# Attention sum of a graph network: which queue issues a group's four value loads

## The chip, the cores and the metric

The kernel runs on one core of one Trainium2 chip. The metric is the device time of one execution in microseconds (us); less is better. The core has five engines with instruction streams of their own: TensorE (PE, matrix products), VectorE (DVE), ScalarE (ACT), GpSimd (POOL) and SyncE (SP), which has no arithmetic and here issues DMAs. ScalarE can issue DMAs too. The engines meet only through semaphores. Sixteen DMA engines move the data; the profile calls the instruction streams that issue to them SPq and ACTq.

## The reference

Four message-passing layers over a graph of 3125 nodes and 103125 edges, sorted by destination, each behind a normalisation and added to its input. The third (L2) is a graph transformer, and the change is in its weighted sum over the edges of a node:

```python
a = jnp.exp(a - amax[edge_dst])
a = a / (jax.ops.segment_sum(a, edge_dst, num_segments=n)[edge_dst] + 1e-12)
ns = jax.ops.segment_sum(vs * a[..., None], edge_dst, num_segments=n).reshape(n, H * H0)
nv = jax.ops.segment_sum(vv * a[..., None, None], edge_dst, num_segments=n).reshape(n, H * H1, 3)
```

Per edge there are 160 values (64 scalar, 96 vector) and 8 heads; the kernel sums value times weight, and the weights themselves, in 168 columns.

## The kernel before

Stages follow each other, with a barrier of all engines between them (`phase`): L0 and L1 by units, the message stage of L2 (which writes `values` to HBM), its softmax, then `attend_units`, `transformer_post`, and layer L3. The change is in `attend_units` alone (L1707 and after).

A tile is 128 edges (128 x 160 values in HBM, 80 KB). A unit is a tile together with a block of 32 nodes (`BLOCK`). Four streams of units (`STREAMS`) run side by side: group g is the unit g of each stream. There are 228 groups (`U.run`, here `n`). The tile number of each unit stands in `unit_tile` in SBUF, four neighbouring numbers per group. Since the numbers are data, an engine loads them into its registers (TENSOR_LOAD, L1734) and computes the HBM address from them.

Per group:

- **SP and ACT** load the values: SP tiles 0 and 1 of a group, ACT tiles 2 and 3 (`load`, `first` = 0 and 2). A load first waits for `p_ready`, that is until the products of the group four before are done, since there are four value buffers (`RUN` = 4, `att_V`). It then counts itself, reads two tile numbers in one TENSOR_LOAD, and issues two DMAs (L1736). SP also stores the running sum `att_acc` of each group to `partial` (L1744), after a wait for `acc_ready`. SP's loop body, over four groups, is load(g + 4), store(g), load(g + 5), store(g + 1) and so on. ACT has only its loads.
- **VectorE** (`products`): waits for the group's four transfers (`loaded[m]`, 64 counts), writes a 0/1 matrix `att_S` (L1772), copies the weights (L1775) and multiplies values by weights in two instructions (L1778) into `att_prod`. Then `gain` for the group before: adds PE's sum to `att_acc` (L1786). Products run one group ahead of the sum.
- **PE** multiplies `att_S` by `att_prod`, once per stream (L1811), into one of two PSUM banks, and waits for `att_acc` of the group before.

The order in each engine's stream is the order of the code; there is no scheduler.

Of the kernel before, what the change touches and what calls it, by code (L numbers as in the profile page):

```python
# [11 lines left out]
P = 128  # L12
# [51 lines left out]
@contextmanager  # L64
def phase(nc, names):

    with ExitStack() as stack:
        sems = {n: stack.enter_context(nc.semaphore(n)) for n in names}
        stack.enter_context(nc.allow_non_contiguous_dma(reason="small strided loads"))
        yield sems  # L70
        for s in sems.values():
            nc.gpsimd.sem_clear(s)
        nc.all_engine_barrier()  # L73
# [207 lines left out]
STREAMS = P // BLOCK  # L281
RUN = 4
# [1424 lines left out]
def attend_units(nc, T, D, S, U, values, scores, partial):  # L1707

    names = ["v_in0", "v_in1", "v_in2", "v_in3", "sums_out0", "sums_out1", "sums_out2", "sums_out3", "zero_ready", "s_ready", "p_ready", "agg_ready", "acc_ready"]
    with phase(nc, names) as s, ExitStack() as st:
        def sb(n, sh, dt=F32):
            return st.enter_context(nc.sbuf_tensor(f"att_{n}", sh, dt))
        loaded, stored = ([s[f"{n}{m}"] for m in range(RUN)] for n in ("v_in", "sums_out"))
        V = [sb(f"V{m}", [P, STREAMS, FEAT]) for m in range(RUN)]
        acc = [sb(f"acc{m}", [P, MSG2]) for m in range(RUN)]
        S1 = [sb(f"S{b}", [P, STREAMS, BLOCK]) for b in range(2)]  # L1720
        prod = [sb(f"prod{b}", [P, STREAMS, MSG2]) for b in range(2)]
        AGG = [T["bank"][4], T["bank"][5]]
        n = U.run

        def reached(engine, sem, value):

            if not isinstance(value, int) or value > 0:
                engine.wait_ge(sem, value)

        def load(engine, kind, g, m, first):  # L1730

            reached(engine, s["p_ready"], g - RUN + 1)
            engine.sem_inc(T["past"], 1)
            _, tiles = nc.values_load_multi_w_load_instructions(T["unit_tile"][0:1, bass.ds(g * STREAMS + first, 2)], engines=[kind], min_val=0, max_val=S.tiles - 1)  # L1734
            for j, t in enumerate(tiles):
                engine.dma_start(V[m][:, first + j, :], values[bass.ds(t * P, P), :]).then_inc(loaded[m], 16)  # L1736

        with nc.Block() as block:
            @block.sync
            def _(sp):  # L1740
                def store(g, i, m):
                    sp.wait_ge(s["acc_ready"], g + 1)
                    sp.sem_inc(T["past"], 1)
                    sp.dma_start(partial[bass.ds(g * P, P), :], acc[m][:, :]).then_inc(stored[m], 16)  # L1744
                for g in range(RUN):
                    load(sp, mybir.EngineType.SP, g, g, 0)
                with sp.Fori(0, n // RUN - 1) as i:
                    for m in range(RUN):
                        g = i * RUN + m
                        load(sp, mybir.EngineType.SP, g + RUN, m, 0)  # L1750
                        store(g, i, m)
                for g in range(n - RUN, n):
                    store(g, g // RUN, g % RUN)
                for m in range(RUN):
                    sp.wait_ge(stored[m], 16 * (n // RUN))

            @block.scalar
            def _(act):
                for g in range(RUN):
                    load(act, mybir.EngineType.Activation, g, g, 2)  # L1760
                with act.Fori(1, n // RUN) as i:
                    for m in range(RUN):
                        load(act, mybir.EngineType.Activation, i * RUN + m, m, 2)

            @block.vector
            def _(dve):
                def products(g, i, m):
                    b = m % 2
                    e = scores[:, :, bass.ds(g * STREAMS, STREAMS)].rearrange("p h j -> p j h")
                    dve.wait_ge(loaded[m], 16 * STREAMS * (i + 1))  # L1770
                    reached(dve, s["agg_ready"], STREAMS * (g - 1))
                    nc.vector.tensor_tensor(S1[b][:, :, :], T["column"][:, :].unsqueeze(1).to_broadcast([P, STREAMS, BLOCK]),  # L1772
                                            T["unit_dst"][:, bass.ds(g * STREAMS, STREAMS)].unsqueeze(2).to_broadcast([P, STREAMS, BLOCK]),
                                            ALU.is_equal).then_inc(s["s_ready"], 1)
                    nc.vector.tensor_copy(prod[b][:, :, FEAT:MSG2], e)  # L1775
                    for lo, hi in ((0, NS), (NS, FEAT)):
                        k = (hi - lo) // HEADS
                        ins = nc.vector.tensor_tensor(prod[b][:, :, lo:hi].rearrange("p j (h k) -> p j h k", k=k), V[m][:, :, lo:hi].rearrange("p j (h k) -> p j h k", k=k),  # L1778
                                                      e.unsqueeze(3).to_broadcast([P, STREAMS, HEADS, k]), ALU.mult)
                    ins.then_inc(s["p_ready"], 1)  # L1780

                def gain(g, i, m):
                    dve.wait_ge(s["agg_ready"], STREAMS * (g + 1))
                    reached(dve, stored[m], 16 * i)
                    reached(dve, s["acc_ready"], g)
                    nc.vector.scalar_tensor_tensor(acc[m][:, :], acc[(m - 1) % RUN][:, :], T["keep"][:, bass.ds(g, 1)], AGG[m % 2][:, 0:MSG2],  # L1786
                                                   ALU.mult, ALU.add).then_inc(s["acc_ready"], 1)
                nc.vector.memset(acc[RUN - 1][:, :], 0.0).then_inc(s["zero_ready"], 1)
                dve.wait_ge(s["zero_ready"], 1)
                products(0, 0, 0)  # L1790
                with dve.Fori(0, n // RUN - 1) as i:
                    for m in range(RUN):
                        g = i * RUN + m
                        products(g + 1, i + (m + 1) // RUN, (m + 1) % RUN)
                        gain(g, i, m)
                for g in range(n - RUN, n):
                    if g + 1 < n:
                        products(g + 1, (g + 1) // RUN, (g + 1) % RUN)
                    gain(g, g // RUN, g % RUN)

            @block.tensor
            def _(pe):
                with pe.Fori(0, n // 2) as i:
                    for b in range(2):
                        g = i * 2 + b
                        pe.wait_ge(s["s_ready"], g + 1)
                        pe.wait_ge(s["p_ready"], g + 1)
                        pe.wait_ge(s["acc_ready"], i * 2 + b)
                        for j in range(STREAMS):
                            rows = slice(j * BLOCK, (j + 1) * BLOCK)  # L1810
                            nc.tensor.matmul(AGG[b][rows, 0:MSG2], S1[b][:, j, :], prod[b][:, j, :], start=True, stop=True).then_inc(s["agg_ready"], 1)  # L1811
# [552 lines left out]
```

## Time and profile before

| | us |
|---|---|
| median of 3 runs | 10642.83 |
| lowest, highest | 10637.43, 10644.12 |
| the profiled execution | 10635.83 |
| its span, first to last instruction | 10634.1 |
| the stretch of the attention sum in it | 6612 to 7321 |

Durations in the rows come from the profiled execution. Times of a row are counted from the start of its span. The profile counts arithmetic as busy, but not register, semaphore and DMA-issuing instructions; those are seen by their line. A row of the order of time joins neighbouring instructions of one engine and kind. The granted clock is TensorE's, 1.00 for 2.4 GHz and 0.50 for 1.2 GHz.

### The profile page before, as it was taken

The numbers are of one execution on the slowest core, as the hardware profiler recorded it, in microseconds if no ns is written. First come the engines' busy times: TensorE is split into PE (matmuls) and PEld (weight loads), VectorE is DVE, ScalarE is ACT, GpSimd is POOL, SyncE is SP. The second block draws the span as 40 slices with busy tenths as digits, with TensorE's granted clock in tenths as the row PEclk, the third lists the DMA queues.
The fourth block names the chain that finished last, engine by engine and source line by source line (L and its number), as shares of the span: only waits on it lengthen the run. The fifth ranks groups of instructions, "written<-read, shape, count | busy, mean of one in ns | idle before, by whom it ended". The sixth has DMA issues, their size and how long they took to land. (4 is left out here: it accounts for less than half of the span.)

```text
span 10634.1 us, 191490 instructions
## 1 busy us (share of the span) xinstructions
PE 6400.7 (60%) x41678; PEld 4166.5 (39%) x41678; DVE 6692.3 (63%) x20438; ACT 3359.0 (32%) x11623; POOL 5893.0 (55%) x5392
## 2 busy tenths in 40 slices
PE   5766736777713777777777730223656666666664
PEld 2444424555511666666666630001322222222222
DVE  4777744666533888888888834444346666666664
ACT  1000011000000455555555520000135555555553
POOL 2777743777730566665656520001138888888883
PEclk6888866666655888888888865555557776777776
DMA  2555552444454333333333322444257878888786
GB/s 72 152 152 152 152 153 61 116 115 114 112 93 40 79 83 85 83 84 82 84 84 83 84 56 74 134 134 91 45 145 143 144 142 144 143 143 144 143 144 155
DMA packets 1104711, 1179.94 MB, mean 111 GB/s; under 512 B 336369, under 2 KB 940236, under 8 KB 1104278
## 3 DMA queue, kind: packets, MB, share of 16 engines
q0 software_dynamic: 341248, 645.24, 31.1%
q1 hardware_dynamic: 510934, 409.76, 13.7%
q10 hardware_dynamic: 252480, 124.41, 4.4%
q8 instruction: 15, 0.25, 0.0%
q14 instruction: 34, 0.28, 0.0%
HBM read 716.45 MB, written 465.60 MB: 111 GB/s over the span
## 5 line engine op out<-in xcount | busy, mean ns | idle before, releaser
L953 PE MATMUL psum<-L3e_prod,L3e_S 128*128 128x480 f32 x1616 | 1174.0, 849 | 926.2 <-ACT L3e_msg L915 888.5
L1261 POOL DMA_INDIRECT msg_Gs<-table_s,msg_mi x808 | 819.7, 1015 | 1166.6 <-DMA msg_y<-direction 980.4
L799 POOL DMA_INDIRECT agg<-L3e_msg,L3e_idx x808 | 1315.9, 1629 | 246.2 <-issue 218.8
L550 POOL DMA_INDIRECT L1u_G<-table_short,L1u_mi x912 | 899.7, 987 | 434.5 <-issue 256.0
L550 POOL DMA_INDIRECT L0u_G<-table_short,L0u_mi x912 | 899.6, 986 | 423.8 <-issue 239.5
L790 POOL DMA_INDIRECT L3e_G<-table,L3e_mi x808 | 798.5, 988 | 521.7 <-DVE L3e_mi L821 273.2
L1262 POOL DMA_INDIRECT msg_Gd<-table_d,msg_mi x808 | 840.1, 1040 | 273.6 <-issue 273.6
L953 PEld LDWEIGHTS psum<-L3e_prod,L3e_S 128*128 128x128 f32 x1616 | 385.5, 272 | 1420.8 <-issue 1294.6
L1537 PE MATMUL psum<-msg_wl,msg_RT 128*128 128x128 f32 (+1 forms) x4848 | 869.1, 328 | 60.2 <-ACT msg_RT L1438 56.7
L1537 PEld LDWEIGHTS psum<-msg_wl,msg_RT 128*128 128x128 f32 (+1 forms) x4848 | 803.0, 241 | 126.0 <-ACT msg_RT L1438 99.3
L915 ACT ACTIVATE L3e_msg<-psum 128x480 f32<-128x480 f32 x808 | 456.9, 566 | 1129.2 <-DMA agg<-L3e_msg,L3e_idx 1113.4
L909 ACT ACTIVATE L3e_Q<-L3e_G,L3e_sh 128x64 f32<-128x64 f32 x2424 | 657.3, 336 | 0.0
L1512 PE MATMUL psum<-ident,msg_xn 128*128 128x128 f32 x808 | 234.2, 387 | 589.3 <-DVE msg_xn L1297 585.7
L1858 POOL DMA_INDIRECT tp_part<-partial,last_row x100 | 99.9, 999 | 880.7 <-POOLq L73 717.9
L1526 PE MATMUL psum<-ident,msg_R 128*128 128x128 f32 (+1 forms) x2424 | 504.6, 326 | 72.2 <-DVE msg_R L1355 62.9
L662 PE MATMUL psum<-L0u_wB,L0u_hidT 64*128 64x224 f32 x1824 | 289.1, 441 | 346.6 <-DVE L0u_prod L588 332.3
L1811 PE MATMUL psum<-att_prod,att_S 128*32 128x168 f32 x1824 | 179.6, 484 | 528.4 <-DVE att_acc L1786 520.7
L662 PE MATMUL psum<-L1u_wB,L1u_hidT 64*128 64x192 f32 x1824 | 320.5, 489 | 283.3 <-DVE L1u_prod L590 275.6
L871 DVE TENSOR_TENSOR L3e_prod<-psum,L3e_Q 128x96 f32<-128x96 f32 x808 | 208.6, 258 | 432.7 <-ACT L3e_Q L910 272.5
L628 ACT ACTIVATE L0u_hidT<-psum 128x256 f32<-128x256 f32 x228 | 87.4, 383 | 1040.3 <-PE psum L654 1015.0
L628 ACT ACTIVATE L1u_hidT<-psum 128x256 f32<-128x256 f32 x228 | 87.4, 383 | 1014.2 <-PE psum L654 1008.4
L1526 PEld LDWEIGHTS psum<-ident,msg_R 128*128 128x128 f32 (+1 forms) x2424 | 328.0, 164 | 168.3 <-DVE msg_R L1355 151.4
(448 smaller groups left out, 16828.8 us busy)
## 6 DMA issues: line engine op xcount, KB each, us to landing
partial<-L0u_acc SPq DMA_DIRECT2D x228, 320.0 KB
values<-msg_V ACTq DMA_DIRECT2D x202, 320.0 KB
L3e_row<-in_src_row SPq DMA_DIRECT2D x202, 256.0 KB, 4.6
partial_count<-L1u_acc SPq DMA_DIRECT2D x228, 226.0 KB
att_V<-values ACTq DMA_DIRECT2D x456, 80.0 KB, 1.9
att_V<-values SPq DMA_DIRECT2D x456, 80.0 KB, 1.9
msg_at<-in_attr SPq DMA_DIRECT2D x202, 130.0 KB
L3e_at<-in_pair SPq DMA_DIRECT2D x202, 128.0 KB, 2.1
```

The costliest lines, as they stand in the source:

```text
L550: pool.indirect_dma_start(G[m][:, j, :], None, table, bass.IndirectOffsetOnAxis(mi[m][:, j:j + 1], 0)).then_inc(gathered[m], 16)
L662: nc.tensor.matmul(W2[b][:, 2 * h + q, 0:W], hidT[b][rows, q * P:(q + 1) * P], wB[rows, :], start=True, stop=True).then_inc(s["w_ready"], 1)
L790: pool.indirect_dma_start(G[b][:, t, :], None, table, bass.IndirectOffsetOnAxis(mi[b][:, t:t + 1], 0)).then_inc(gathered[b], 16)
L799: pool.indirect_dma_start(agg[t], bass.IndirectOffsetOnAxis(idx[b][:, t:t + 1], 0), msg[t][:, :], None, compute_op=ALU.add).then_inc(added ...
L909: nc.scalar.activation(q[:, B0 + NS * k:B0 + NS * (k + 1)], g[:, 0:NS], ACT.Copy, scale=e[:, k + 1:k + 2])
L915: nc.scalar.activation(msg[t][:, :], AGG[t % 2][:, 0:msg_w], ACT.Copy).then_inc(s["msg_ready"], 1)
L953: nc.tensor.matmul(AGG[t % 2][:, 0:msg_w], Sk[b][:, t, :], prod[t][:, :], start=True, stop=True).then_inc(s["agg_ready"], 1)
L1261: pool.indirect_dma_start(Gs[b][:, t, :], None, table_s, bass.IndirectOffsetOnAxis(mi[b][:, t:t + 1], 0)).then_inc(gathered[b], 16)
L1262: pool.indirect_dma_start(Gd[b][:, t, :], None, table_d, bass.IndirectOffsetOnAxis(mi[b][:, TG + t:TG + t + 1], 0)).then_inc(gathered[b], 16)
L1512: ins = nc.tensor.transpose(TB[:, t // 2 * P:(t // 2 + 1) * P], slots, T["ident"][:, :])
L1526: ins = nc.tensor.transpose(RB[q][0:n, k * P:(k + 1) * P], R[q][:, k * P:k * P + n], T["ident"][:, :])
L1537: ins = nc.tensor.matmul(UB[q][:, lo:hi], RT[q][0:n, k * P:(k + 1) * P], wl[0:n, k, :], start=(k != 1), stop=(k != 0))
```

## The change

One engine now issues all four loads of a group: SP for even groups, ACT for odd ones. The four tile numbers come in one TENSOR_LOAD. The waits, the buffers, the count that `loaded[m]` has to reach and the order of the stores stay. VectorE's and PE's streams stay as they are, one line number further down.

```diff
-        def load(engine, kind, g, m, first):
+        def load(engine, kind, g, m):
 
             reached(engine, s["p_ready"], g - RUN + 1)
             engine.sem_inc(T["past"], 1)
-            _, tiles = nc.values_load_multi_w_load_instructions(T["unit_tile"][0:1, bass.ds(g * STREAMS + first, 2)], engines=[kind], min_val=0, max_val=S.tiles - 1)
+            _, tiles = nc.values_load_multi_w_load_instructions(T["unit_tile"][0:1, bass.ds(g * STREAMS, STREAMS)], engines=[kind], min_val=0, max_val=S.tiles - 1)
             for j, t in enumerate(tiles):
-                engine.dma_start(V[m][:, first + j, :], values[bass.ds(t * P, P), :]).then_inc(loaded[m], 16)
+                engine.dma_start(V[m][:, j, :], values[bass.ds(t * P, P), :]).then_inc(loaded[m], 16)
...
-                for g in range(RUN):
-                    load(sp, mybir.EngineType.SP, g, g, 0)
+                for g in range(0, RUN, 2):
+                    load(sp, mybir.EngineType.SP, g, g)
                 with sp.Fori(0, n // RUN - 1) as i:
                     for m in range(RUN):
                         g = i * RUN + m
-                        load(sp, mybir.EngineType.SP, g + RUN, m, 0)
+                        if m % 2 == 0:
+                            load(sp, mybir.EngineType.SP, g + RUN, m)
                         store(g, i, m)
...
-                for g in range(RUN):
-                    load(act, mybir.EngineType.Activation, g, g, 2)
+                for g in range(1, RUN, 2):
+                    load(act, mybir.EngineType.Activation, g, g)
                 with act.Fori(1, n // RUN) as i:
-                    for m in range(RUN):
-                        load(act, mybir.EngineType.Activation, i * RUN + m, m, 2)
+                    for m in range(1, RUN, 2):
+                        load(act, mybir.EngineType.Activation, i * RUN + m, m)
```

The start of SP's loop body before: the wait for the products (L1734 ISA), the load of two tile numbers, their register steps (two per number), two transfers with an address step each, and the store of the sum (L1744); the REGISTER_ALU is an address for the next group.

```order
L1734 ISA
L1734 TENSOR_LOAD unit_tile
L1734 ISA x4
L1736 ISA
L1736 DMA att_V<-values 128x160
L1736 ISA
L1736 DMA att_V<-values 128x160
L1744 ISA
L1744 DMA partial<-att_acc 128x168
L1728 REGISTER_ALU
```

The same place now. Behind it follow the second store (of group g + 1) and then the load for group g + 6.

```order
L1734 ISA
L1734 TENSOR_LOAD unit_tile
L1734 ISA x8
L1736 ISA
L1736 DMA att_V<-values 128x160
L1736 ISA
L1736 DMA att_V<-values 128x160
L1736 ISA
L1736 DMA att_V<-values 128x160
L1736 ISA
L1736 DMA att_V<-values 128x160
L1744 ISA
```

One wait and one TENSOR_LOAD stand ahead of four transfers, where there stood one of each ahead of two; the number steps went from 4 to 8 per load.

The start of ACT's loop body before, with the same names:

```order
L1734 ISA
L1734 TENSOR_LOAD unit_tile
L1734 ISA x4
L1736 ISA
L1736 DMA att_V<-values 128x160
L1736 ISA
L1736 DMA att_V<-values 128x160
L1728 REGISTER_ALU
```

And now:

```order
L1734 ISA
L1734 TENSOR_LOAD unit_tile
L1734 ISA x8
L1736 ISA
L1736 DMA att_V<-values 128x160
L1736 ISA
L1736 DMA att_V<-values 128x160
L1736 ISA
L1736 DMA att_V<-values 128x160
L1736 ISA
L1736 DMA att_V<-values 128x160
```

ACT too has four transfers behind one TENSOR_LOAD, and no store between its loads.

## Rows read from the trace of the kernel before

**Rows 1.** Busy time by engine, attention sum; columns named in the row above.

```profile
core 0: us, PE busy (x) PEld busy (x) DVE busy (x) ACT busy (x) POOL busy (x), PEclk, DMA share, GB/s
6612.00:7321.00 709.00, 179.58 (x1824) 52.54 (x1824) 339.70 (x1141) 0.00 (x0) 0.00 (x0) 0.50 0.49 133
```

**Rows 2.** Groups of instructions, same stretch: busy us, mean ns | idle before <-releasers.

```profile
L1811 PE MATMUL psum<-att_prod,att_S 128*32 128x168 f32 x1824 | 179.6, 484 | 528.4 <-DVE att_acc L1786 520.7 <-DVE att_prod L1778 7.7
...
L1772 DVE TENSOR_TENSOR att_S<-column,unit_dst 128x128 f32<-128x128 f32 x228 | 66.6, 292 | 365.9 <-DMA att_V<-values 364.9 <-PE psum L1811 1.0
```

**Rows 3.** SP's instructions by line: duration ns min/median/max, first and last start.

```profile
L1734 SPq FUSED_REGOPS  x680: 60/152/180, 6613.4 to 7313.6; - x170
L1734 SPq SEQ_ASSERT  x456: 18/18/23, 6613.6 to 7313.8; - x152
L1734 SPq TENSOR_LOAD <-unit_tile x228: 473/558/684, 6612.6 to 7312.7; - x114
...
L1736 SPq FUSED_REGOPS  x456: 51/51/51, 6613.9 to 7314.4; - x152
L1736 SPq MOVE att_V<-values x456: 29/29/38, 6614.0 to 7314.5; - x152
L1736 SPq DMA_DIRECT2D att_V<-values x456: 332/333/357, 6614.1 to 7314.5; - x152
...
DMA to landing us min/median/max: 1.7/1.9/2.5
...
L1743 SPq EVENT_SEMAPHORE  x228: 17/17/17, 6624.4 to 7319.4; - x114
...
L1744 SPq DMA_DIRECT2D partial<-att_acc x228: 332/356/375, 6624.6 to 7319.4; - x114
L1744 SPq FUSED_REGOPS  x224: 46/46/46, 6624.5 to 7315.0; - x112
L1744 SPq MOVE partial<-att_acc x224: 29/29/29, 6624.6 to 7315.1; - x112
```

**Rows 4.** Order of time: start us, us from first start to last end, engine.

```profile
6902.57 0.86 SPq L1736 DMA_DIRECT2D att_V<-values  x2
...
6903.69 0.36 SPq L1744 DMA_DIRECT2D partial<-att_acc  x1
...
6903.93 0.79 PE L1811 MATMUL psum<-att_prod,att_S 128*32 128x168 f32 x8 [2.51 <-DVE att_acc L1786]
...
6905.55 0.87 SPq L1736 DMA_DIRECT2D att_V<-values  x2
...
6908.78 0.87 SPq L1736 DMA_DIRECT2D att_V<-values  x2
```

**Rows 5.** Waits of SP's queue, same stretch: us in total, times, longest.

```profile
SPq L1743 <- DVE att_acc L1786: 2.4, 2, 1.3
```

**Rows 6.** TENSOR_LOADs of the message passes, line L510, columns as in rows 3.

```profile
L510 ACTq TENSOR_LOAD <-unit_tile x456: 480/489/1018, 193.6 to 2891.9; - x152
L510 SPq TENSOR_LOAD <-unit_tile x456: 472/854/1237, 195.1 to 2892.6; - x152
```

**Rows 7.** Start of the attention sum: L1734 to 6622.1, then order of time.

```profile
L1734 SPq TENSOR_LOAD <-unit_tile x4: 476/480/684, 6612.6 to 6619.9; - x4
...
6614.10 10.27 SPq L1736 DMA_DIRECT2D att_V<-values  x10
```

**Rows 8.** End of the attention sum in order of time, VectorE.

```profile
7316.40 0.29 DVE L1772 TENSOR_TENSOR att_S<-column,unit_dst 128x128 f32<-128x128 f32 x1 [1.26 <-DMA att_V<-values]
...
7317.51 0.38 DVE L1786 SCALAR_TENSOR_TENSOR att_acc<-att_acc,keep,psum 128x168 f32<-128x168 f32 x1
...
7318.94 0.39 DVE L1786 SCALAR_TENSOR_TENSOR att_acc<-att_acc,keep,psum 128x168 f32<-128x168 f32 x1 [1.05 <-PE psum L1811]
```

**Rows 9.** L1016, last stage: durations, then its size in the DMA issues.

```profile
L1016 SPq DMA_DIRECT2D L3post_part<-agg x20: 373/476/3884, 10479.4 to 10583.7; - x20
...
L3post_part<-agg SPq DMA_DIRECT2D x20, 1200.0 KB
```

## The prediction

> **What bounds the kernel now.** I first read the row of the stretch in which the attention sum runs [rows 1]: 6612 to 7321 us of the span, 6.7% of it, with the VectorE (DVE) busy for 339.7 of 709 us and TensorE (PE) for 179.6, ScalarE (ACT) and GpSimd at nothing and the 16 DMA engines at a share of 0.49. No engine is full. The chain of work that ended last lies in later stages and says nothing here, so I read the groups of instructions in that stretch and what ended their idle time [rows 2]: the first VectorE instruction of a group (att_S, L1772) waited 364.9 us in 227 waits for the DMA that brings att_V, 1.6 us in each of the 228 groups. PE's 520.7 us of waiting are for att_acc, so for VectorE, which waited for the DMA: one cause.
>
> Why do the values come late? A group's four transfers land 1.9 us after their issue (median; longest 2.5) [rows 3], and four buffers let a load start three groups ahead, so latency is not it. The order of time [rows 4] shows SP's queue in an even beat: two value loads, one store, and again, with starts of the load pairs at 6902.57, 6905.55 and 6908.78. From SP's first value transfer of the stage at 6614.1 to its last at 7314.5 [rows 3] there are 227 steps, 3.085 us each. In the waits of SP's queue stand only 2.4 us, 2 times, on att_acc [rows 5]. SP therefore never stops for anything in the loop. It issues for 3.085 us per group, and VectorE waits for it.
>
> What fills the beat [rows 3, 4]? One load is a wait with its count (0.017), the address (the short FUSED_REGOPS, 0.060), the TENSOR_LOAD of two tile numbers (0.558), per tile number a FUSED_REGOPS and an assert (0.152 + 0.018), and per transfer 0.051 + 0.029 + 0.333. One store is 0.017 + 0.046 + 0.029 + 0.356. Sum: 0.635 + 0.340 + 0.826 + 0.448 = 2.249 us in 17 instructions. The beat from 6902.57 to 6905.55 has no turn of the loop in it and is 2.98 us; the rest, 0.73 us over 17 instructions, is 0.043 us between one instruction and the next. The mean of 3.085 is longer by the loop's turn and the scatter of the TENSOR_LOAD (0.473 to 0.684).
>
> **The change on SP.** Per two groups SP had two loads of two tiles and two stores. Now it has one load of four tiles and two stores. The order ahead shows it: tile number steps and transfers are as many as before (4 and 4 per two groups), and loop and address steps are as many per loop body. What goes, once per two groups, is one wait with its count, one address step and one TENSOR_LOAD: 0.017 + 0.060 + 0.558 + 3 x 0.043 = 0.764 us. There are 114 such pairs: 87.1 us, all of it on the path, since SP never waited.
>
> **The TENSOR_LOAD of four.** The trace has only loads of two. Ends for the price of two more values: nothing, and as much again as the whole instruction, 0.558 us. A third point: SP's same instruction in the message stages (L510) has a median of 0.854 us while ACT's there has 0.489 [rows 6], so its time depends on traffic, which means that it waits for a memory. With no store yet in the queue it took 0.48 at the stage's start [rows 7]. I take a fixed part like the dearest register instruction, 0.152 us, and the rest of the shortest, 0.473 - 0.152 = 0.321 us, as trips for two values [rows 3]. Two more values then cost 0.32 us. I take this because it lies between the ends, and because the nearest row, the shortest load of two, leaves no more than that once an instruction's own cost is off. Net per pair: 0.764 - 0.321 = 0.443; times 114, 50.5 us.
>
> The Trainium skill has two statements on this, and they pull apart. "Runtime: NRT & Kernel Launch", section Instruction fetch mechanics, has such register loads at about 200 ns a register even in bulk; two more would be an estimated 0.4 us, and the saving 114 x 0.36 = 41 us. No row here shows it for a load of four; 0.473 for two would agree. "DMA: Bandwidth & Descriptors", section Latency and other measured facts, gives a floor of about 600 ns, which several values share; by that the saving is the whole 87 us. The row of 0.473 is under that floor, so the trace differs there.
>
> **What lies beside.** ACT issued half of every load, now all of every odd one: also four transfers per two groups, and it loses the same 114 heads and has no store. By SP's durations it needs at most 5.73 - 2 x (0.448 + 4 x 0.043) = 4.5 us per pair, where SP needs 6.17 - 0.443 = 5.73. It stays hidden by 1.2 us a pair. VectorE is busy 339.7 / 228 = 1.49 us per group [rows 1], 3.0 per pair, some 3.2 with its own pauses; PE's block of eight takes 0.79 us [rows 4]. Both are under 5.73, so VectorE still waits, now mostly ahead of even groups. DMA moves the same bytes in less time: 0.49 x 3.085 / 2.86 = 0.53, room enough. TensorE's granted clock is 0.50, the 1.2 GHz level, over this stretch [rows 1] and does not set its end.
>
> **New waits on SP.** Two stores now stand between loads, and a store waits for att_acc of its group. When SP has issued load g+4 and comes to store(g+1), it needs the sum of g+1, which follows the products of g+2, whose load SP ended 5.73 us before. Landing 1.9, products and sum 1.5: about 3.4 us, with a pause 3.6. Margin over 2 us, and 0.6 more for the first store. If landing took over 4 us, SP would wait, and the next load queues behind it; the longest in the trace is 2.5 [rows 3]. At the start SP has two loads of four, about 8 us, before load(4) asks for the products of group 0. Their last transfer is issued some 3.6 us after the start (1.5 to the first one now, two more tile numbers 0.5, three steps of a transfer 1.6), lands 1.9 later and is worked off in 1.4: 6.9 us. No wait, or well below 1 us once.
>
> **The tail.** Before, the last transfer is issued at 7314.5; VectorE takes up group 227 at 7316.40, and the last sum starts at 7318.94 [rows 8]. Now SP's last load is group 226, and 227 (ACT's) is there already. After the last landing come two product rounds in place of one: one round more, 1.6 us (7316.40 to 7317.51 + 0.38 is 1.49 from att_S to the end of the sum, and some 0.1 to the next). SP's stores are behind by then and hide in that time.
>
> **Sum.** 50.5 - 1.6 = 48.9 us. The profiled execution took 10635.8 us (span 10634.1), so 10586.9; the median of the runs is 7.0 above the profiled one, which gives 10593.9, rounded 10594 (-0.46%).
>
> **Rivals.**
> A. One trip for all four: the TENSOR_LOAD of four costs 0.558. Saving 87.1 - 1.6 = 85.5 us: 10557. For it: ACT's and SP's quiet loads are all but constant (0.48 to 0.49). Against: nothing shows that the second value was free.
> B. The load of four costs double, 1.116 us (or 0.85 and a longer queue of stores ahead of it). Net 0.206 x 114 - 1.6 = 21.9 us: 10621, on the edge of what can be told. For it: L510's 0.854 shows that trips get dearer with traffic. Against: then the instruction would have no fixed part at all.
> C. Slower. SP's queue takes four transfers in a row less well than two and a store. If only two may be under way, the third waits for the first to land: 1.9 - 2 x 0.536 = 0.83 us per pair. (0.536 is 0.051 + 0.029 + 0.333 and three gaps, one transfer's step.) Then 114 x (0.83 - 0.443) + 1.6 = 46 us more: 10689. It decides from 0.443 us per pair, 0.11 us per issue. For it: in the last stage, issues of node sums (L1016) took 0.476 median and 3.9 at most [rows 9], so an issue can be held up. Against: those are far larger (1200 KB each against 80), and here SP's start shows ten value transfers in a row, no store between, issued within 10.27 us [rows 7], while the longest of 456 took 0.357 [rows 3].
> D. The change has no effect, because VectorE needs the time for something else that the profile puts down to DMA: within 0.2%, about 10640.
>
> **How the numbers follow.** Forecast 0.50, A 0.30, B 0.14, C 0.04, D 0.02. A measurement of this kernel can tell about 0.2%, 21 us, so faster means under 10621.5. Faster: 0.50 + 0.30 + half of B 0.07 = 0.87. Same: 0.07 + 0.02 = 0.09. Slower: 0.04. The range runs from A, with 7 us for a run's scatter, to B with 4: 10550 to 10625; C and D are out, and some of A and B.
>
> **What would show it.** In the profile after: 114 TENSOR_LOADs on L1734 in each of the two queues, not 228, their median on SP near 0.88 us (forecast), 0.56 (A) or 1.12 (B); SP's value transfers still at 0.333; the stretch of the attention sum near 660 us (A 623, B 687); VectorE's wait for att_V near 316 us, in about half as many long waits; SP's own waits still at the tail alone. I am wrong if SP shows waits inside the loop, if an issue grows by 0.1 us, or if other stages move by more than a few us.

## The result and the profile after

| | before | after |
|---|---|---|
| median of the runs, us | 10643.48 (4 runs, 10637.43 to 10648.75) | 10524.20 (4 runs, 10514.62 to 10532.27) |
| the profiled execution, us | 10635.83 | 10514.62 |
| its span | 10634.1 | 10512.9 |
| ratio, 95% interval | | 0.9888 (0.9871 to 0.9905) |

The kernel became 119 us faster, 1.1%; the forecast was 49 us, and the lower end of the range 93. Most of it lies in one place. The stretch from the first TENSOR_LOAD of the attention sum to the issue of its last store was 7319.4 - 6612.6 = 706.8 us [rows 3] and is now 7208.5 - 6609.4 = 599.1 us: 107.7 us less. The row of the busy times over that stretch, columns as in [rows 1]:

```profile
6609.00:7211.00 602.00, 179.60 (x1824) 52.53 (x1824) 339.92 (x1141) 0.00 (x0) 0.00 (x0) 0.50 0.58 157
```

VectorE and PE did the same work in the same time (339.9 and 179.6 us); it only stands closer together. TensorE's granted clock is still the 1.2 GHz level. The 16 DMA engines went from a share of 0.49 to 0.58. The groups of instructions and what ended the idle time before them, as in [rows 2]:

```profile
L1812 PE MATMUL psum<-att_prod,att_S 128*32 128x168 f32 x1824 | 179.6, 484 | 420.6 <-DVE att_acc L1787 411.4 <-DVE att_prod L1779 9.3
...
L1773 DVE TENSOR_TENSOR att_S<-column,unit_dst 128x128 f32<-128x128 f32 x228 | 65.7, 288 | 244.1 <-DMA att_V<-values 242.0 <-PE psum L1812 2.1
```

The wait for the values fell from 364.9 to 242.0 us (in 112 waits, so ahead of every second group, where there were 227). The instructions of the two queues by line, as in [rows 3]:

```profile
L1734 SPq FUSED_REGOPS  x568: 60/147/180, 6610.0 to 7199.9; - x190
L1734 SPq SEQ_ASSERT  x456: 18/18/23, 6610.2 to 7200.1; - x152
L1734 SPq TENSOR_LOAD <-unit_tile x114: 295/360/527, 6609.4 to 7198.8; - x114
L1734 ACTq TENSOR_LOAD <-unit_tile x114: 305/308/537, 6609.4 to 7196.3; - x114
...
L1736 SPq DMA_DIRECT2D att_V<-values x456: 332/333/363, 6611.2 to 7202.0; - x152
...
DMA to landing us min/median/max: 1.7/2.0/3.2
...
L1744 SPq DMA_DIRECT2D partial<-att_acc x228: 332/351/365, 6621.2 to 7208.5; - x114
```

Here is the surprise. A TENSOR_LOAD of four numbers takes 0.360 us on SP, where one of two took 0.558, and 0.308 on ACT. Twice the numbers cost a third less. The transfers are issued in 0.333 us as before, and landing went from 1.9 to 2.0 us.

The order of time in the middle of the stage, for SP and the first VectorE instruction of each group, shows the new beat:

```profile
6900.51 0.29 DVE L1773 TENSOR_TENSOR att_S<-column,unit_dst 128x128 f32<-128x128 f32 x1 [2.11 <-DMA att_V<-values]
...
6901.91 0.28 DVE L1773 TENSOR_TENSOR att_S<-column,unit_dst 128x128 f32<-128x128 f32 x1
...
6902.11 1.96 SPq L1736 DMA_DIRECT2D att_V<-values  x4
...
6904.34 1.05 SPq L1744 DMA_DIRECT2D partial<-att_acc  x2
...
6905.72 0.29 DVE L1773 TENSOR_TENSOR att_S<-column,unit_dst 128x128 f32<-128x128 f32 x1 [2.19 <-DMA att_V<-values]
...
6907.30 1.95 SPq L1736 DMA_DIRECT2D att_V<-values  x4
```

SP issues four transfers, two stores, and four transfers again, 5.2 us apart. VectorE waits 2.1 us ahead of SP's group and not at all ahead of ACT's. In the waits of SP's queue over the whole stretch the sums are met 3 times, at the stage's end:

```profile
SPq L1743 <- DVE att_acc L1787: 3.4, 3, 1.4
```

So SP still never stops in the loop, and still sets the pace. From its first value transfer at 6611.2 to its last at 7202.0 a pair of groups takes 5.23 us, where it took 6.17.

The other 13.5 us of the two spans' difference lie in stages whose code the change does not touch: 3.2 ahead of the attention sum, 9 in the stage behind it (`transformer_post`) and the rest in the last layer. The busy times of `transformer_post`, before, after, and in the experiment `eight` below, which is slower than both kernels in the attention sum:

```profile
7323.00:7687.00 364.00, 206.96 (x525) 110.61 (x525) 131.94 (x235) 61.32 (x200) 99.90 (x100) 0.51 0.24 27
```

```profile
7212.00:7567.00 355.00, 197.85 (x525) 104.52 (x525) 132.02 (x235) 61.40 (x200) 99.92 (x100) 0.55 0.24 27
```

```profile
7351.00:7715.00 364.00, 206.95 (x525) 110.52 (x525) 132.01 (x235) 61.04 (x200) 99.93 (x100) 0.51 0.23 27
```

The stage is 9 us shorter where TensorE's mean granted clock was 0.55 instead of 0.51 over it. That does not follow the length of the attention sum: over the ten traced kernels of this document the stage took 355 to 365 us at a mean clock of 0.55 to 0.51, and it was short (356 and 357 us) in `counts` and `split_four` too, whose attention sums are 89 and 185 us longer than the changed kernel's. So I do not count it as the change's.

### The profile page after: what moved, and what is told of

Same layout as the page of the kernel before. It is cut to its first block and busy times, and to the rows that moved or that the text cites. A ratio compares the mean times of both kernels' runs of the same rounds, so it can differ in the third digit from the quotient of the medians.

```text
span 10512.9 us, 190698 instructions
## 1 busy us (share of the span) xinstructions
PE 6380.6 (61%) x41678; PEld 4166.7 (40%) x41678; DVE 6699.7 (64%) x20438; ACT 3359.6 (32%) x11623; POOL 5882.3 (56%) x5392
## 5 line engine op out<-in xcount | busy, mean ns | idle before, releaser
L1812 PE MATMUL psum<-att_prod,att_S 128*32 128x168 f32 x1824 | 179.6, 484 | 420.6 <-DVE att_acc L1787 411.4
```

## The experiments

All times of a stretch below are from the first TENSOR_LOAD of the attention sum to the issue of its last store; 706.8 us before, 599.1 us after.

### Only whole groups: `whole_twos`

```diff
-            _, tiles = nc.values_load_multi_w_load_instructions(T["unit_tile"][0:1, bass.ds(g * STREAMS, STREAMS)], engines=[kind], min_val=0, max_val=S.tiles - 1)
+            tiles = []
+            for first in (0, 2):
+                _, two = nc.values_load_multi_w_load_instructions(T["unit_tile"][0:1, bass.ds(g * STREAMS + first, 2)], engines=[kind], min_val=0, max_val=S.tiles - 1)
+                tiles += two
```

> The changed kernel, but each load reads its four tile numbers in two TENSOR_LOADs of two (SP even groups, ACT odd, as in the change). Only the merging of the number loads is undone. Theory W (a TENSOR_LOAD of four costs less than one of two, by its count alone): the loads of two cost 0.49 on ACT and 0.48 to 0.56 on SP again; SP's pair of groups grows by about 0.77 us and one address step of 0.10, 114 times, +99 us: about 10620. Rival Q (the load was dear because two queues loaded numbers and stored in each group at the same time, so its price follows the rhythm of the queues): loads of two stay at 0.36 on SP and 0.31 on ACT; +0.49 us per pair, +56 us: about 10580.

Measured: 10609.64 us beside 10626.88 of the kernel before on that chip, ratio 0.9985 (0.9976 to 0.9995). Stretch 7295.1 - 6606.1 = 689.0 us, 90 more than in the changed kernel. The instructions on the line of the number loads:

```profile
L1736 SPq TENSOR_LOAD <-unit_tile x228: 467/473/744, 6606.1 to 7285.8; - x114
L1736 ACTq TENSOR_LOAD <-unit_tile x228: 478/491/578, 6606.1 to 7282.5; - x114
```

Loads of two cost the same in the new rhythm (0.491 on ACT, 0.489 before), so rival Q falls. It also divides the gain: giving whole groups to one engine brings 706.8 - 689.0 = 17.8 us, reading the four numbers at once the other 89.9. The expected 99 us was 9 too much. The second of two loads in a row takes 0.47 on SP, where I had counted nearly 0.57; the next experiment but one has the two on lines of their own.

### Only the load of four: `split_four`

```diff
-            _, tiles = nc.values_load_multi_w_load_instructions(T["unit_tile"][0:1, bass.ds(g * STREAMS + first, 2)], engines=[kind], min_val=0, max_val=S.tiles - 1)
-            for j, t in enumerate(tiles):
+            _, tiles = nc.values_load_multi_w_load_instructions(T["unit_tile"][0:1, bass.ds(g * STREAMS, STREAMS)], engines=[kind], min_val=0, max_val=S.tiles - 1)
+            for j, t in enumerate(tiles[first:first + 2]):
```

> The kernel before, but each engine's load reads all four tile numbers in one TENSOR_LOAD and uses its own two. The other half of the change (whole groups by one engine) is left out. Theory W: the load costs 0.36 on SP and 0.31 on ACT in place of 0.56 and 0.49; SP's group changes by -0.19 for the load and +0.53 for two more number steps, +0.34 us 228 times, +78 us: about 10720. Rival Q: the load stays at 0.56 and 0.49, +0.53 us per group, +121 us: about 10765. My forecast's term (each further number costs 0.16): load 0.88, about 10838.

Measured: 10708.82 us, ratio 1.0071 (1.0055 to 1.0088). Stretch 7391.5 - 6607.7 = 783.8, 77.0 us longer than before, where theory W had 78 and rival Q 121.

```profile
L1734 SPq TENSOR_LOAD <-unit_tile x228: 294/300/522, 6607.7 to 7384.3; - x114
L1734 ACTq TENSOR_LOAD <-unit_tile x228: 305/309/334, 6607.7 to 7376.1; - x114
```

The load of four is cheap in the old rhythm too. On SP its median is even 0.300, not the 0.36 of theory W, so 77 beside 78 is closer than the terms behind it; what made up for the difference was not looked for. Merging alone loses all the same, since each number read brings its register step and assert, and here half of them are for nothing. The change's gain needs both halves.

### One, two and three numbers: `counts`

```diff
+            if m < 2:
+                tiles = list(nc.values_load_multi_w_load_instructions(T["unit_tile"][0:1, bass.ds(g * STREAMS, 3)], engines=[kind], min_val=0, max_val=S.tiles - 1)[1])
+                tiles += list(nc.values_load_multi_w_load_instructions(T["unit_tile"][0:1, bass.ds(g * STREAMS + 3, 1)], engines=[kind], min_val=0, max_val=S.tiles - 1)[1])
+            else:
+                tiles = list(nc.values_load_multi_w_load_instructions(T["unit_tile"][0:1, bass.ds(g * STREAMS, 2)], engines=[kind], min_val=0, max_val=S.tiles - 1)[1])
+                tiles += list(nc.values_load_multi_w_load_instructions(T["unit_tile"][0:1, bass.ds(g * STREAMS + 2, 2)], engines=[kind], min_val=0, max_val=S.tiles - 1)[1])
```

> The changed kernel with other number loads, each count on its own line: groups 0 and 1 of four read 3 + 1 numbers, groups 2 and 3 read 2 + 2 (SP the even, ACT the odd ones). ACT's queue is the quiet one to read. If one read of the memory takes up to four words and a load of another count is done in single reads: 1 about 0.31, 2 0.49, 3 about 0.67, 4 0.31. If the price falls with the count for another reason, 3 lies between 0.49 and 0.31 and 1 is above 0.49. By my forecast's model (fixed part and so much per number): 1 at 0.32 to 0.40, 3 at 0.65. Time near 10620 by the first and third.

Measured, for three (L1735), one (L1736) and two (L1738, L1739) numbers:

```profile
L1735 ACTq TENSOR_LOAD <-unit_tile x57: 701/709/720, 6597.9 to 7266.8; - x57
L1736 ACTq TENSOR_LOAD <-unit_tile x57: 280/282/291, 6599.4 to 7268.3; - x57
L1738 ACTq TENSOR_LOAD <-unit_tile x57: 488/497/506, 6602.1 to 7272.8; - x57
L1738 SPq TENSOR_LOAD <-unit_tile x57: 487/623/736, 6602.9 to 7275.8; - x57
L1739 ACTq TENSOR_LOAD <-unit_tile x57: 478/487/643, 6603.1 to 7273.9; - x57
L1739 SPq TENSOR_LOAD <-unit_tile x57: 469/471/484, 6603.9 to 7277.2; - x57
```

One 0.282, two 0.49, three 0.709, and the aligned four 0.308. Up to three, each number costs (0.709 - 0.282) / 2 = 0.21 us on a fixed 0.07. Four break the line. That is what the first reading foresaw; "the price falls with the count" is out. On SP the first load of two, which follows two stores and the wait, takes 0.623, the second 0.471. The stretch is 688.5 us, as in `whole_twos` (689.0). The whole time was 10590.33 us in a single run, 30 under what I wrote; with that stretch the difference lies in other stages.

### Four numbers, 8 bytes off: `offset8`

```diff
-            T["unit_tile"], T["last_row"] = kept("unit_tile", [1, U.count], I32), kept("last_row", [P, STREAMS, S.node_tiles], I32)
+            T["unit_tile"], T["last_row"] = kept("unit_tile_wide", [1, U.count + 4], I32)[:, 2:U.count + 2], kept("last_row", [P, STREAMS, S.node_tiles], I32)
```

> The changed kernel with the table of tile numbers moved by 8 bytes in SBUF, so that a group's four numbers no longer start at a multiple of 16 bytes. If the load of four is cheap because it is one aligned read of 16 bytes: it rises to 0.49 or more on ACT (two reads), and the time by 114 x 0.2 = 20 us, to about 10545. If the count alone decides: 0.31 on ACT, 0.36 on SP, 10524.

```profile
L1734 SPq TENSOR_LOAD <-unit_tile_wide x114: 865/939/1143, 6617.8 to 7275.0; - x114
L1734 ACTq TENSOR_LOAD <-unit_tile_wide x114: 899/916/932, 6617.9 to 7272.0; - x114
```

Not 0.49 but 0.916, which is the price of four single numbers (0.07 + 4 x 0.21 = 0.91). Of the two readings written down before the run, "the count alone decides" is out; the other had the direction right and the size too small. The stretch is 7285.1 - 6617.8 = 667.3 us, 68.2 more than in the changed kernel; the load's growth on SP, 114 x (0.939 - 0.360), gives 66. The whole time was 10593.86 us in a single run, where I had about 10545. Nearly two thirds of the change's gain hang on where the table lies in SBUF.

### Eight numbers, and four off by 4 bytes: `eight`

```diff
+            if m < 2:
+                tiles = list(nc.values_load_multi_w_load_instructions(T["unit_tile"][0:1, bass.ds((g - m) * STREAMS, 8)], engines=[kind], min_val=0, max_val=S.tiles - 1)[1])
+                tiles = tiles[4 * m:4 * m + 4]
+            else:
+                tiles = list(nc.values_load_multi_w_load_instructions(T["unit_tile"][0:1, bass.ds(g * STREAMS - 1, 4)], engines=[kind], min_val=0, max_val=S.tiles - 1)[1])[1:4]
+                tiles += list(nc.values_load_multi_w_load_instructions(T["unit_tile"][0:1, bass.ds(g * STREAMS + 3, 1)], engines=[kind], min_val=0, max_val=S.tiles - 1)[1])
```

> Number loads of other kinds in the changed kernel: groups 0 and 1 of four read eight numbers from a multiple of 32 bytes in one TENSOR_LOAD and use four; groups 2 and 3 read four numbers that start 4 bytes before a multiple of 16 bytes, and one alone. If a read takes an aligned block of 16 bytes at once: eight cost 0.31 + 0.21 = 0.5 to 0.55 on ACT, and four off by 4 bytes 0.92 like those off by 8. If only a load of exactly four has a short way: eight take 0.07 + 8 x 0.21 = 1.75. If misalignment cost were just one more block read: four off by 4 bytes 0.5.

```profile
L1735 ACTq TENSOR_LOAD <-unit_tile x57: 543/553/569, 6603.1 to 7326.1; - x57
L1738 ACTq TENSOR_LOAD <-unit_tile x57: 902/912/922, 6607.7 to 7332.5; - x57
L1739 ACTq TENSOR_LOAD <-unit_tile x57: 273/281/420, 6609.5 to 7334.4; - x57
```

Eight aligned numbers (L1735) take 0.553 us, one more block of four for 0.245. Four that start 4 bytes early (L1738) take 0.912. The first of the three readings had all of this; a short way for exactly four (1.75) and one more block read for a bad start (0.5) are out. So the times fit a TENSOR_LOAD from SBUF that takes a full aligned block of 16 bytes in one trip (0.245 us) and other words singly (0.21 us). A load of a full block and single words together, or of eight off the line, was not run, so how it splits such a load is not shown. The boundaries are counted from the table's start, whose own address no run shows. The whole time of this kernel, 10659.82 us in a single run, says nothing about the load: each number read in vain pays its register steps.

### The changed kernel again: `changed_again`

> The changed kernel once more, on another chip and beside its own runs of the kernel before. If the attention sum alone moved, its stretch is again 108 us shorter (602 against 710), the ratio is 1 - 108/10640 = 0.990, and the 9 us by which the stage behind it was shorter in the first profile are scatter that can come or go.

Measured: 10520.67 us beside 10629.85, ratio 0.9902 (0.9885 to 0.9918). The stretch is 7212.5 - 6612.9 = 599.6 us, and the TENSOR_LOADs have 0.350 and 0.309. The gain repeats at 109 us, close to the attention sum's own 107.7. The stage behind was short again (355 us, granted clock 0.55). Two traces of one kernel can't part that from the change; that `counts` and `split_four` are short there too, and `eight` is not, speaks against a tie.

### Taking load off SP's queue: `own_stores`

Each queue stores the sums of the groups that it loads.

```diff
-                    for m in range(RUN):
+                    for m in range(0, RUN, 2):
                         g = i * RUN + m
-                        if m % 2 == 0:
-                            load(sp, mybir.EngineType.SP, g + RUN, m)
-                        store(g, i, m)
+                        load(sp, mybir.EngineType.SP, g + RUN, m)
+                        store(sp, g, m)
...
                     for m in range(1, RUN, 2):
-                        load(act, mybir.EngineType.Activation, i * RUN + m, m)
+                        g = i * RUN + m
+                        load(act, mybir.EngineType.Activation, g + RUN, m)
+                        store(act, g, m)
```

> The changed kernel with one more step: ScalarE's queue stores the sums of odd groups, SP those of even ones, so that each queue has one load of four and one store per two groups. Theory (SP's queue alone sets the stage): SP's pair falls from 5.24 by one store with its wait, 0.61, to 4.63 us, 114 times, -70 us against the changed kernel. Rival (after the change VectorE or landing times set the pace too, since half its waits are gone): less than 30 us.

Measured: 10449.13 us, ratio to the kernel before 0.9830 (0.9814 to 0.9847), 72 us under the changed kernel in the same series (10520.67). The stretch is 7149.3 - 6620.7 = 528.6 us, 70.5 shorter: one store per pair, as written. SP's pairs of groups follow each other every (7142.1 - 6622.6) / 113 = 4.60 us, where I had 4.63. This is the direct test that SP's queue is the bound: no work was taken away, only the engine that issues it.

It shows one thing more. ACT's loads had no store ahead of them until now, and took 0.308 us with hardly any scatter; now they do:

```profile
L1734 SPq TENSOR_LOAD <-unit_tile x114: 295/350/685, 6620.7 to 7139.0; - x114
L1734 ACTq TENSOR_LOAD <-unit_tile x114: 305/348/627, 6620.7 to 7138.5; - x114
```

With stores in its queue ACT's load scatters like SP's.

### And without the range check: `own_stores_unchecked`

```diff
-            _, tiles = nc.values_load_multi_w_load_instructions(T["unit_tile"][0:1, bass.ds(g * STREAMS, STREAMS)], engines=[kind], min_val=0, max_val=S.tiles - 1)
+            _, tiles = nc.values_load_multi_w_load_instructions(T["unit_tile"][0:1, bass.ds(g * STREAMS, STREAMS)], engines=[kind], min_val=0, max_val=S.tiles - 1,
+                                                                skip_runtime_bounds_check_because="unit_tile is a clamped count of tiles")
```

> As the run before it, and the tile numbers are used without the range check in registers (they are clamped where they are made): no register step and no assert per number. Theory: a further 4 x 0.25 = 1.0 us per pair, to 3.6 us, -115 us more, unless VectorE binds first: its two rounds with pauses take some 3.1 to 3.3 us. So 180 to 185 us below the changed kernel, near the point where VectorE takes over.

Measured: 10325.60 us, ratio 0.9712 (0.9696 to 0.9728), 195 us under the changed kernel, where I had 180 to 185. The stretch is 7012.1 - 6608.5 = 403.6 us. Now the groups of instructions, SP's value transfers by line, and the waits of SP's queue up to 7010 us read:

```profile
L1778 DVE TENSOR_TENSOR att_S<-column,unit_dst 128x128 f32<-128x128 f32 x228 | 65.9, 289 | 53.0 <-DMA att_V<-values 43.8 <-PE psum L1817 4.1 <-issue 3.3
...
L1737 SPq DMA_DIRECT2D att_V<-values x456: 331/333/362, 6609.3 to 7005.1; - x152
...
SPq L1741 <- DVE att_acc L1792: 1.0, 1, 1.0
SPq L1733 <- DVE att_prod L1784: 1.0, 1, 1.0
```

VectorE's wait for the values is down to 43.8 us of the 364.9, and its own 340 us of work fill 84% of the stretch. But SP's queue still waits for next to nothing (2.0 us in all), and its pairs of groups follow each other every (7005.1 - 6609.3) / 113 = 3.50 us. A pair has 19 instructions now; with their medians and 0.043 us behind each they make 3.33 us, and the loop's turn comes on top. So the queues still set the pace, and VectorE, at 3.0 us of work per pair and its pauses, is only just behind them; the point where it takes over is near and was not reached. The DMA engines are nearer to their limit too: a share of 0.85 over the stretch, with values landing after 2.4 us (median). This kernel beats both others; the tile numbers are clamped by VectorE where they are made, which is what makes the check dispensable.

## Why the prediction was wrong

**The step that failed** is the one on the TENSOR_LOAD of four. I put two more numbers at +0.32 us, between "nothing" and +0.558. They cost 0.360 - 0.558 = -0.198 us. Neither of my ends lay below zero: I left out that a load of four could be the cheaper one, and gave no reason. The term was to take 114 x 0.32 = 37 us from the saving and added 114 x 0.198 = 23 us instead, 59 us in all, and that is the whole miss in the attention sum: 48.9 + 59 = 108, and 107.7 were measured.

**The model behind it** was half right. Up to three numbers the instruction does pay per number, and dearer than I had it: 0.21 each on 0.07, not 0.16 on 0.152 (`counts`). The Trainium skill's statement in "Runtime: NRT & Kernel Launch", section Instruction fetch mechanics, of about 200 ns per register agrees with 0.21 for single words. With 0.308 us for an aligned four, its "even for bulk" does not agree. The same page of the Trainium skill, section Terms, has the instruction as one that loads registers from HBM; here it reads SBUF. The Trainium skill's floor of about 600 ns in "DMA: Bandwidth & Descriptors", section Latency and other measured facts, is above the 0.282 us measured for one number. The step that my model lacked is the aligned 16-byte block, which costs little more than one number (`offset8`, `eight`). Off the line the model was close: I had 0.88 us for four on SP, and 8 bytes off they take 0.939. Two numbers, as the kernel before had them, are a poor buy: 0.49 us for half a block.

**The instructions that go**, 0.764 us per pair and 87.1 us in all, held: with the load's -0.198 they make 114 x 0.962 = 109.7 us, less the tail 108.1, beside the 107.7 measured.

**The bound** was right: SP's queue before and after, ACT hidden, no new wait on SP inside the loop (its only waits are the 3.4 us at the stage's end). `own_stores` shows it by moving issues alone.

**The tail** was right. The last transfer is issued at 7202.0 and the last store at 7208.5, 6.5 us, where it was 7314.5 to 7319.4, 4.9 us: 1.6 us more. These are the two rounds, in the order of time after:

```profile
7204.00 0.29 DVE L1773 TENSOR_TENSOR att_S<-column,unit_dst 128x128 f32<-128x128 f32 x1 [2.30 <-DMA att_V<-values]
...
7205.41 0.29 DVE L1773 TENSOR_TENSOR att_S<-column,unit_dst 128x128 f32<-128x128 f32 x1
...
7207.98 0.39 DVE L1787 SCALAR_TENSOR_TENSOR att_acc<-att_acc,keep,psum 128x168 f32<-128x168 f32 x1 [1.05 <-PE psum L1812]
```

**The rivals.** A (the load stays at 0.558, 10557) was the nearest and still 33 us too high. B (double, 1.116 us) fell as well; even 8 bytes off the line the load takes 0.939. C (SP's queue takes four transfers in a row less well) fell: 0.333 us per issue, though landing rose to 2.0 and at most 3.2 us, and SP's waits for the sums did not appear in the loop. D fell with the result itself and with `own_stores`.

**The range** ended at A, so it had no room for a load of four below the load of two; with the attention sum's own gain alone the time would be 10594 - 59 = 10535, still under 10550. The last 11 us of the 119 are no part of the mechanism but lie in other stages: the second series has 109, with 107.7 and 107.2 in the attention sum.

## What to carry to other kernels

When an engine whose queue issues DMAs waits for nothing while another waits for its transfers, add up every instruction of the queue, register steps and checks too: here 2.25 of 3.09 us per group were instructions and nearly all of the rest the gaps between them, and moving one store, merging one load or dropping a check paid what its instructions and gaps cost. In a kernel like this one, read numbers for registers in full, aligned blocks of four words from SBUF, and only those that are used. And where a trace has one size of an instruction only, let the bounds of another size reach below zero as well.

## What the runs showed of the hardware

- TENSOR_LOAD of int32 words from SBUF, on ScalarE's queue: 1 word 0.282 us, 2 0.49, 3 0.709, 4 off a 16-byte boundary 0.912 to 0.916, 4 on it 0.308, 8 on it 0.553.
- On SP, whose loads follow stores, the price scatters upward: 0.471 us for the second of two loads of two words and 0.623 for the first (`counts`); 0.300 (`split_four`) to 0.360 us for four words. On ScalarE's queue the median went from 0.308 to 0.348 and the longest to 0.627 once that queue stored too (`own_stores`), so the stores have a part in it. How it depends on them is open: in `split_four` each load on SP follows a store and the median is still 0.300.
- Each number used with a range check costs a queue 0.147 to 0.152 + 0.018 us and two gaps, about 0.25 us; taking them away gave 528.6 - 403.6 = 125 us over 114 pairs of groups, 1.1 us per pair for four numbers on each queue, or 0.27 each.
- TensorE's mean granted clock over the stage behind was between 0.51 and 0.55 in ten kernels with the same code there, and the stage took 365 to 355 us.
